# Six instead of five of sixteen drive products on GpSimd in a selective scan

### Which function is being tuned?

```python
def selective_scan(u, dt, A, Bm, Cm, D):
    dA = jnp.exp(dt[..., None] * A)
    dBu = dt[..., None] * Bm[:, :, None, :] * u[..., None]

    def step(h, inp):
        dA_t, dBu_t = inp
        h = dA_t * h + dBu_t
        return (h, h)
    h0 = jnp.zeros((u.shape[0], E, D_STATE), u.dtype)
    _, hs = jax.lax.scan(step, h0, (dA.transpose(1, 0, 2, 3), dBu.transpose(1, 0, 2, 3)))
    y = jnp.einsum('lben,bln->ble', hs, Cm)
    return y + u * D
```

### What was edited?

The list of places at which GpSimd makes the drive product has six entries instead of five, and the later ones are moved. Everything else follows from the list: which engine makes a drive, which pairs ScalarE copies, and what the waits count.

```diff
-POOL_PAIRS = (1, 4, 7, 10, 13)
+POOL_PAIRS = (1, 4, 6, 9, 12, 14)
```

### What does the profiler show before the change?

One profiled execution on the slowest core, in us unless ns is written; L12 is line 12 of the kernel. 1 busy time (PEld: TensorE's weight loads), 2 busy tenths in 40 slices (PEclk: granted clock), 3 DMA queues, 4 the chain that ended last, 5 costly groups with the idle time before them and its releaser, 6 DMA issues. The chain is left out here.

```text
span 5639.6 us, 90563 instructions
## 1 busy us (share of the span) xinstructions
PE 4434.3 (79%) x24346; PEld 1388.1 (25%) x24346; DVE 4020.2 (71%) x4768; ACT 3053.3 (54%) x6232; POOL 1904.1 (34%) x1904
## 2 busy tenths in 40 slices
PE   5865777777777659978489999999999999997538
PEld 1232111111111123336222222222222222222223
DVE  2367999999999615545588888888888888880232
ACT  2366555555555461110077777777777777784204
POOL 0122899999999510020011111111111111111202
PEclk9987666666666778985599999999999999997859
DMA  5356111111111210023422222222222222212403
GB/s 109 88 180 221 37 40 40 39 40 40 40 39 40 75 36 13 20 68 109 122 47 49 48 48 49 48 48 45 43 43 43 46 49 48 48 40 72 129 15 83
DMA packets 214960, 343.15 MB, mean 61 GB/s; under 512 B 78221, under 2 KB 171265, under 8 KB 213762
## 3 DMA queue, kind: packets, MB, share of 16 engines
q1 hardware_dynamic: 153698, 241.18, 18.1%
q0 software_dynamic: 53888, 91.68, 6.1%
q10 hardware_dynamic: 6944, 5.02, 0.3%
HBM read 215.82 MB, written 121.02 MB: 60 GB/s over the span
## 5 line engine op out<-in xcount | busy, mean ns | idle before, releaser
L1955 DVE TENSOR_REDUCE sb_att_pm<-att_ps_m 128x2 f32<-128x784 f32 (+10 forms) x1920 | 1874.4, 1027 | 415.2 <-PE att_ps_m L1914 358.1
L1937 ACT ACTIVATE sb_att_prob<-att_ps_s 128x448 f32<-128x448 f32 (+5 forms) x3744 | 1701.6, 536 | 626.0 <-PE att_ps_s L1885 544.8
L1980 POOL DMA_DIRECT2D mid_att<-sb_att_o x896 | 448.2, 501 | 2175.2 <-ACT sb_att_o L1944 2047.9
L1885 PE MATMUL att_ps_s<-sb_att_qb,sb_att_kb 64*128 64x448 bf16 (+5 forms) x3744 | 928.0, 356 | 134.1 <-issue 55.4
L1900 PE MATMUL att_ps_o<-sb_att_prob,sb_att_vh 128*32 128x448 f32 (+5 forms) x7488 | 1025.7, 545 | 9.1 <-issue 9.1
L914 DVE TENSOR_TENSOR_SCAN sb_scan_h<-scan_ps_dt,sb_scan_last,sb_scan_drive 128x448 f32<-128x448 f32 x896 | 963.7, 1131 | 0.0
L946 POOL TENSOR_TENSOR sb_scan_ch<-sb_scan_h,sb_scan_mid 128x896 f32<-128x896 f32 x448 | 920.9, 2078 | 8.6 <-DVE sb_scan_h L914 8.1
L878 ACT ACTIVATE scan_ps_dt<-scan_ps_dt,sb_scan_a_neg 128x448 f32<-128x448 f32 x896 | 506.7, 604 | 588.9 <-PE scan_ps_dt L852 588.9
L1914 PE MATMUL att_ps_m<-sb_att_kb,sb_att_qb 64*128 64x392 bf16 (+10 forms) x3840 | 622.8, 353 | 146.2 <-DVE sb_att_pm L1955 85.5
L852 PE MATMUL scan_ps_dt<-sb_scan_dtq,sb_scan_sel 96*128 96x448 bf16 x896 | 364.5, 504 | 194.5 <-DVE sb_scan_h L914 193.8
L1885 PEld LDWEIGHTS att_ps_s<-sb_att_qb,sb_att_kb 64*128 64x128 bf16 x3744 | 275.7, 93 | 980.7 <-ACT sb_att_prob L1937 856.0
(11 more groups left out here) (253 smaller groups left out, 4006.3 us busy)
## 6 DMA issues: line engine op xcount, KB each, us to landing
sb_att_qb<-mid_q_rows SPq DMA_DIRECT2D x768, 49.0 KB
sb_scan_mid<-mid_mamba SPq DMA_DIRECT2D x28, 896.0 KB
mid_mamba<-sb_inp_res POOLq DMA_DIRECT2D x28, 672.0 KB, 6.0
mid_dt_parts<-sb_inp_parts POOLq DMA_DIRECT2D x28, 672.0 KB, 6.4
sb_att_kb<-mid_k_rows SPq DMA_DIRECT2D x128, 147.0 KB
mid_att<-sb_att_o POOLq DMA_DIRECT2D x896, 15.8 KB
sb_norm_o<-mid_att SPq DMA_DIRECT2D x84, 168.0 KB
mid_vals<-sb_qk_v SPq DMA_DIRECT2D x4, 3200.0 KB
```

What stands on the lines that cost most here:

```text
L1885: mult = pe.matmul(ps_s[s][:, live:CH], kb2[rows, p, k0:k0 + KT], qb2[rows, p, q0 + live:q0 + CH], start=True, stop=lo >= hi)
L1937: act.activation(prob[:, s, kt % 4, live:CH], ps_s[slot(p, tile, NT, NS)[0]][:, live:CH], ACT.Exp).then_inc(exps.sem, 1)
L1955: dve.tensor_reduce(pm[:, h, t, 2 * k:2 * k + 2], ps_m[s][:, :, 0:w], AX_X, ALU.max).then_inc(max_read.sem, 1)
L1980: pool.dma_start(A["att"][bass.ds(n * 4 + k, 1), :, c * CH:c * CH + CH].rearrange("g r t -> (g r) t"), o4[32 * k:32 * k + HD + 1, bank, :] ...
```

### How long did it take before?

| what | value |
|---|---|
| time, median of 3 | 5638.7 us (5628.16 to 5639.85) |
| the profiled execution's own time | 5641.57 us |
| its span | 5639.6 us |
| busy share of the span | PE 79%, DVE 71%, ACT 54%, POOL 34% |
| granted TensorE clock, mean over the span | 0.828 |

### What was predicted before the run?

VectorE was taken to bound the scan stage: one drive less saves 1.23 us a round, 34 us over 28 rounds, less 3 us for waits, so 31 us saved and 5608 us expected, between 5596 and 5624 us.

### What happened to the run time?

The edit saved 0.59% of the run time.

With six drives on GpSimd the kernel takes 5607.41 us, the median of 5 runs (5593.33 to 5610.08), against 5638.7 us before (5628.16 to 5644.19). The ratio is 0.9941, with a 95% interval of 0.9924 to 0.9957: 24 to 43 us less.

What follows compares the result with a forecast made beforehand.

Steps and rivals of the forecast that it cites:

- VectorE bounds the stage, GpSimd waits for it: Scan stage: VectorE, busy 295.5 of 300 us, sets the pace; GpSimd, busy 276.4, idles before its drives until VectorE scans.
- A drive costs VectorE 1.23 us, 34 us in all: VectorE's scan-stage round: one drive product less was to save 1.23 us a round, 34 us over 28 rounds.
- 3 us lost to waits in so tight a balance: Scan stage: allowance of 3 us for waits let through by the tight GpSimd-VectorE balance, leaving 31 us saved.
- GpSimd's round grows to 46.0 us, about 98% of VectorE's 46.7 us: Scan stage: GpSimd's round goes from 43.9 to 46.0 us with 22 products, just under VectorE's 46.7 us.
- GpSimd's lags of three and more pairs cover the closer places: GpSimd's drives: its lags of three and more pairs were to cover places 4 and 6, 12 and 14.
- The way to the other side: GpSimd keeps 0.71 us waits before drives; round 50.3 us, sums and scans wait, about 5703 us; slower given 0.05.

### Why was the prediction right?

In this stage a round is 16 pairs of channel groups over 448 tokens. For each pair a drive product makes the scan's input, VectorE scans, GpSimd multiplies the states by C, and TensorE sums over the states and spreads the inputs of later pairs; the list gives the places in the round at which GpSimd makes the drive.

The main cause of the 31 us is the work taken off VectorE. VectorE set the pace of the scan stage before (busy for 295.5 of 300 us) and after (296.0), and a round of 16 pairs went from 47.41 to 46.31 us, 1.10 us for one drive product less; 28 rounds of that are 30.8 us, and the whole stage became 29.4 us shorter. Five drives at five of the new places (1, 4, 6, 9, 12) kept the round at 47.48 us and the time at 1.0014 of before (1.0003 to 1.0025): without the sixth drive nothing is gained.

- **VectorE bounds the stage, GpSimd waits for it.** Right. When one of GpSimd's six drive products was cut to 8 of 448 columns, which took 11 us in 300 off its work, with all else as in the change, the round stayed at 46.28 us.
- **A drive costs VectorE 1.23 us, 34 us in all.** A little too much. It was read from starts early in the stage, where two scans up to the next drive take 2.29 us; in the middle of the stage it is 2.21 us, which makes 1.13 us a drive, and the rounds show 1.10 us.
- **3 us lost to waits in so tight a balance.** Not there. VectorE's idle time before its drives, 17.1 us between 640 and 1800 us before, was 14.6 us after. The 3 us happened to stand for the oversized price of the drive, 28 rounds of 1.23 us against 28 of 1.10, so that 31 us came out. That the forecast of 5608 us was met within 1 us is partly luck: the stage itself gave 29.4 us of the 31.3 us between the medians.
- **GpSimd's round grows to 46.0 us, about 98% of VectorE's 46.7 us.** The share was right: GpSimd was busy for 295.3 of 300 us, 98.4%. Both rounds were reckoned a little long: a product was put at 2.06 us and products start 2.04 us apart, so 22 of them and a store's issue of 0.6 us make 45.5 us, and VectorE's round was 46.31 us. Seven drives show that this was the limit: GpSimd busy for 297.7 us, VectorE for 278.6, a round of 47.83 us and a time 1.0022 of before (1.0012 to 1.0033), slower than with five.
- **GpSimd's lags of three and more pairs cover the closer places.** True of this list, but the reason given doesn't carry: it would have passed other lists as well. Six drives at the five old places and 15, where 13, 15 and the next 1 lie two apart, took 47.21 us a round and 0.9982 of the time before (0.9973 to 0.9992): of the gain of 1.10 us a round 0.20 us. There TensorE's sum over the states waits for GpSimd's late product by C, the next pair's spread (dt·u laid out over the partitions, which VectorE's drive needs) stands behind it in TensorE's order, and VectorE waits for that spread (32.7 us between 640 and 1800 us, 2.3 us with the change's places). That wait follows late sums at the lower level of TensorE's clock (34 of 67) and hardly any at the higher (1 of 13). With the sums put two steps later the same six places took 46.16 us a round and 0.9935 of the time (0.9915 to 0.9956); the later sums with five drives left 47.42 us. The narrow place was the lag of six pairs with which TensorE's sum follows, and which the prediction did not look at.
- **The way to the other side: GpSimd keeps its 0.71 us wait before each drive, and the time rises to 5703 us.** It didn't happen: 21.8 us over 158 drives, 0.14 us each. That wait had been for VectorE's scans; it was GpSimd's spare time, and the sixth product used it up.

The Trainium skill, "GPSIMD Engine Reference", section "Engine selection", lists elementwise work of two inputs as VectorE's and not GpSimd's, since GpSimd needs about twice the time. The trace agrees on the ratio, 2076 ns against 1092 ns for the same 128x896 product. By that table alone no drive would go to GpSimd; here the sixth on it still paid 1.10 us a round, with GpSimd's round the shorter one, and a seventh cost more than that.

### What carries over to other kernels?

Where two engines share a loop, work out the round of each from start-to-start times, and move work until the rounds meet: here with six of sixteen drives on GpSimd they met at 98%, and a seventh lost all of the gain. At such a balance the places matter as much as the number: look for the engine that waits in order for the newly loaded one, and see what stands behind that wait. TensorE's sum put two steps later (with room in the buffers) took the same loss away as a better spacing.

### What did the runs show of the hardware?

GpSimd and VectorE did not slow each other when both were nearly full. VectorE's drive product took 1091 ns before, with GpSimd busy for 92% of the time, and 1092 ns after, at 98%; GpSimd's drive product took 2074 and 2076 ns. The Trainium skill, "Advanced Engine Details and Errata", section "GPSIMD Details", says that GpSimd shares a read and a write interface with VectorE, which conflicts with VectorE instructions in a mode that takes two ports or with two inputs in SBUF. VectorE's drives and scans here have one of their two tensor inputs in PSUM, and neither engine got slower, which fits; no run here shows a conflict.

The same sums and spreads on TensorE have two lengths, by the two levels of its clock (1.2 and 2.4 GHz). In the kernel with six drives at 1, 4, 7, 10, 13, 15 eight matmuls of the sum took 1.72 us and two of a spread 0.93 us at the lower level, as from 1122.4 to 1134 us (granted clock 0.50), and 0.96 and 0.55 us at the higher, as from 1116 to 1122 us (0.99); the mean between 640 and 1800 us is 0.63, so most of the stage ran at the lower level.

```profile
1117.65 0.96 PE L843 MATMUL scan_ps_y<-sb_scan_ch,sb_scan_ysel 128*32 128x448 f32 x8
1119.26 0.55 PE L852 MATMUL scan_ps_dt<-sb_scan_dtq,sb_scan_sel 96*128 96x448 bf16 x2 [0.66 <-DVE sb_scan_h L914]
...
1123.67 1.72 PE L843 MATMUL scan_ps_y<-sb_scan_ch,sb_scan_ysel 128*32 128x448 f32 x8 [0.27 <-POOL sb_scan_ch L946]
1125.33 0.93 PE L852 MATMUL scan_ps_dt<-sb_scan_dtq,sb_scan_sel 96*128 96x448 bf16 x2
```

In the trace the loss of those places goes with the lower level as well as with the late GpSimd; no run sets the clock apart from the rest. Between 640 and 1800 us 67 sums of the longer length waited 0.1 us or more for GpSimd, 0.57 us on average, and behind 34 of them VectorE's next drives waited for the spread, 26.3 us in all. Of 13 such sums of the shorter length, 0.71 us late on average, one was followed by such a wait, 0.2 us. With seven drives it is 91 of 111 late sums of the longer length and 1 of 23 of the shorter. With the six places and the sums two steps later no sum waited so long at either level, so the later sum takes the loss away at the lower level too.
